# Attention loop of a transformer layer: the order of TensorE's work in the eight slots of a unit, and v placed by halves

## What was changed

TensorE's list in a unit is put in another order. The two k projections go from the slots 6 and 7 of the even unit to the slot 0 of the odd one. The value products keep the slots 1, 3, 5 and 7: their last group is no longer split over the slots 0 and 1 in odd units, and group 1 moves from slot 6 to slot 5, group 2 stays in slot 7. Logits and output projection move from slot 5 to slot 6, the halves of v from the slots 2 and 4 to 4 and 6. v is copied from PSUM by halves, and `v_placed` and `projected_v` count halves. ScalarE takes the scaled inputs before the second exponential, and the first part of q, the two halves of v and the second part of q each an exponential later; `norm_again` goes behind the eighth. VectorE takes the input statistics in odd units only; the output statistics, the priorities and the mask go one or two places later, into the next unit, and the residual addition and the logits' maximum half a slot later. GpSimd's list and the DMA issues are not touched.

```diff
@@ -494,7 +494,7 @@
                 pe.wait_ge(xh_ready, upto(p))
                 pe.wait_ge(xg_ready, upto(min(p, OPEN) - 1))
                 if p > OPEN:
-                    pe.wait_ge(v_placed, p)
+                    pe.wait_ge(v_placed, 2 * p)
             for t in (2 * half, 2 * half + 1):
                 last = nc.tensor.transpose(banks(p)["x"][:, t * P:(t + 1) * P], xh[:, p % 2, t], c["ident"][:])
             if half == 1:
@@ -509,15 +509,16 @@
                 if what == "k":
                     pe.wait_ge(rest_k if p < OPEN else rest_q, upto(p - 1) if p < OPEN else upto(p))
                 if what == "v":
-                    wait(pe, v_placed if p < OPEN else rest_k, p if p < OPEN else upto(p))
+                    wait(pe, v_placed if p < OPEN else rest_k, 2 * p if p < OPEN else upto(p))
+            if half == 1 and what == "v" and p > OPEN:
+                pe.wait_ge(v_placed, 2 * p + 1)
             bank = banks(p)[what]
             w = c["wqkv"][:, kind(p)]
             if what == "v":
                 for t in (2 * half, 2 * half + 1):
                     last = nc.tensor.matmul(bank[:, t * D:(t + 1) * D], xg[:, t * P:(t + 1) * P], w[:, 2 * D:3 * D],
                                             start=True, stop=True)
-                if half == 1:
-                    last.then_inc(projected_v, 1)
+                last.then_inc(projected_v, 1)
             elif what == "q":
                 last = nc.tensor.matmul(bank[:, half * S:(half + 1) * S], w[:, 0:D], xg[:, half * S:(half + 1) * S],
                                         start=True, stop=True)
@@ -561,7 +562,7 @@
                 if n == 0:
                     pe.wait_ge(rest_k, upto(0))
                 if n == 2:
-                    pe.wait_ge(v_placed, OPEN)
+                    pe.wait_ge(v_placed, 2 * OPEN)
 
             keys = slice(qt * P, (qt + 1) * P) if is_local(u) else slice(0, S)
             half = slice(HALF * e, HALF * e + KMAX)
@@ -602,7 +603,7 @@
 
             if q == 0 and kt == 0:
                 wait(pe, oT_ready, u)
-                pe.wait_ge(v_placed, u // 2 + 1)
+                pe.wait_ge(v_placed, u + 1)
             if kt == 0:
                 pe.wait_ge(exp_done, 16 * u + 4 * q + 4)
             n = P if is_local(u) else S
@@ -677,20 +678,18 @@
                 if first is not None:
                     turn_x(first, 0)
                     turn_x(first, 1)
-                elif there(u - 1):
-                    p_v(u - 1, 3, 0)
+                if second is not None:
+                    project_in(second, "k", 0)
+                    project_in(second, "k", 1)
             if hp == 1:
                 if there(u - 1):
-                    if first is not None:
-                        p_v(u - 1, 3, 0)
+                    p_v(u - 1, 3, 0)
                     p_v(u - 1, 3, 1)
                 if routes(u - 3):
                     pe.wait_ge(y_ready, min(u - 1, U))
                     pe.wait_ge(logits_read, batch(u - 3) + 1)
                     count_tokens(u - 3)
             if hp == 2:
-                if second is not None:
-                    project_in(second, "v", 0)
                 if first is not None:
                     project_in(first, "q", 0)
                 if there(u - 1):
@@ -711,6 +710,10 @@
                         pe.wait_ge(mT_ready, u + 1)
                     turn_max(u + 1)
             if hp == 4:
+                if second is not None:
+                    project_in(second, "v", 0)
+                if first is not None:
+                    project_in(first, "q", 1)
                 if there(u + 1):
                     pe.wait_ge(mT_ready, u + 2)
                 elif not there(u - 1) and routes(u - 3):
@@ -719,27 +722,19 @@
                     turn_oN(u - 1)
                 if routes(u - 2):
                     turn_x1(u - 2)
-                if second is not None:
-                    project_in(second, "v", 1)
-                if first is not None:
-                    project_in(first, "q", 1)
-            if hp == 5:
+            if hp == 5 and there(u):
+                p_v(u, 1, 0)
+                p_v(u, 1, 1)
+            if hp == 6:
                 if routes(u - 2):
                     logits(u - 2)
                 if there(u - 1):
                     project(u - 1)
-            if hp == 6:
-                if there(u):
-                    p_v(u, 1, 0)
-                    p_v(u, 1, 1)
-                if first is not None:
-                    project_in(first, "k", 0)
-            if hp == 7:
-                if there(u):
-                    p_v(u, 2, 0)
-                    p_v(u, 2, 1)
-                if first is not None:
-                    project_in(first, "k", 1)
+                if second is not None:
+                    project_in(second, "v", 1)
+            if hp == 7 and there(u):
+                p_v(u, 2, 0)
+                p_v(u, 2, 1)
 
         pe.wait_ge(first_loaded, 16 * len(needed_first))
         turn_first(0)
@@ -783,7 +778,7 @@
         pe.wait_ge(exp_done, 16 * U)
         pe.wait_ge(max_done, 16 * U)
         pe.wait_ge(oT_ready, U)
-        pe.wait_ge(v_placed, NPAIR)
+        pe.wait_ge(v_placed, 2 * NPAIR)
         tail.tensor(pe)
 
     @block.scalar
@@ -791,7 +786,7 @@
         def scale_shift(p, h=None):
             act.wait_ge(xT_ready, upto(p, 1 if h is None else h))
 
-            wait(act, projected_v, p)
+            wait(act, projected_v, 2 * p)
             k = 2 * kind(p)
             nc.scalar.activation(xg[:, columns(h)], banks(p, h)["x"], ACT.Identity, scale=c["ln"][:, k:k + 1],
                                  bias=c["ln"][:, k + 1:k + 2]).then_inc(xg_ready, 1)
@@ -826,7 +821,7 @@
 
         def place_v(p, h):
 
-            act.wait_ge(projected_v, p + 1)
+            act.wait_ge(projected_v, 2 * p + (h + 1 if p > OPEN else 2))
             wait(act, v_cleared, 3)
             if p >= OPEN:
                 wait(act, pv_done, 4 * (2 * p + h + 1 - VBUF))
@@ -834,8 +829,7 @@
             dst = vp[:, (2 * p + h) % VBUF].rearrange("p k (u g j) w -> p (k u) g j w", g=2, j=4)
             for g in range(2):
                 last = nc.scalar.copy(dst[:, :, g, :, 16 * g:16 * g + DH], src[:, :, g])
-            if h == 1:
-                last.then_inc(v_placed, 1)
+            last.then_inc(v_placed, 1)
 
         def copy_bv():
             act.wait_ge(later_loaded, 16 * len(needed_later))
@@ -906,10 +900,10 @@
                 exponential(u, 0)
             if second is not None:
                 first_part_k(second)
+            if first is not None:
+                scale_shift(first)
             if there(u):
                 exponential(u, 1)
-            if first is not None:
-                scale_shift(first)
             if routes(u - 3):
                 copy_counts(u - 3)
             if there(u - 1):
@@ -932,26 +926,26 @@
                 exponential(u, 4)
             if there(u - 1) or routes(u - 2):
                 copy_turned(u)
+            if there(u):
+                exponential(u, 5)
             if first is not None:
                 first_part_q(first)
             if second is not None:
                 place_v(second, 0)
             if there(u):
-                exponential(u, 5)
+                exponential(u, 6)
             if second is not None:
                 place_v(second, 1)
-            elif routes(u - 2):
-                norm_again(u - 2)
-            if there(u):
-                exponential(u, 6)
-            if first is not None:
-                second_part_q(first)
-            if second is not None and routes(u - 2):
+            if second is None and routes(u - 2):
                 norm_again(u - 2)
             if there(u):
                 exponential(u, 7)
+            if first is not None:
+                second_part_q(first)
             if routes(u - 2):
                 gate_exp(u - 2)
+            if second is not None and routes(u - 2):
+                norm_again(u - 2)
 
         act.dma_start(block_q[:], blockq_in).then_inc(mask_loaded, 16)
         act.dma_start(block_k[:], blockk_in).then_inc(mask_loaded, 16)
@@ -1144,51 +1138,51 @@
             early = second + 2 if second is not None and second + 2 < NPAIR else None
             late = first + 1 if first is not None and first + 1 < NPAIR else None
             at = (hp, e)
-            if at == (0, 0) and routes(u - 3):
-                top_priority(u - 3)
-            if at == (0, 1) and routes(u - 3):
+            if at == (0, 0):
+                if routes(u - 3):
+                    priorities(u - 3)
+                if routes(u - 2):
+                    statistics(u - 2)
+            if at == (0, 1):
+                if routes(u - 3):
+                    top_priority(u - 3)
+                if routes(u - 2):
+                    mean_variance(u - 2)
+            if at == (1, 0) and routes(u - 3):
                 expert_mask(u - 3)
-            if at == (1, 0) and routes(u - 3):
```

(37 more changed lines are left out.)

## What the kernel has to compute

```python
def _mha(q, k, v, w_in, b_in, w_out, b_out, n_head):
    ...
    s = jnp.einsum('bqhd,bkhd->bhqk', qh, kh)
    a = jax.nn.softmax(s, axis=-1)
    o = jnp.einsum('bhqk,bkhd->bqhd', a, vh).reshape(B, Lq, D)
    return o @ w_out.T + b_out
...
xl = _layer_norm(x, ln_l_g, ln_l_b)
xg = _layer_norm(x, ln_g_g, ln_g_b)
...
return local + glb
...
x = _layernorm(x + _L0_attn_ref(x, ...), axis=-1)
x = _layernorm(x + _L0_ffn_ref(x, ...), axis=-1)
```

## Where the time went without the edit

| what | value |
|---|---|
| time, median of 3 runs | 693.2 us |
| span of the profiled execution | 709.5 us |
| TensorE busy | 620.1 us (87%) |
| VectorE busy | 560.8 us (79%) |
| ScalarE busy | 482.7 us (68%) |
| GpSimd busy | 445.7 us (63%) |
| chain that ended last | TensorE 68%, ScalarE 12%, DMA 6%, VectorE 5% |
| input transpositions of two pairs in turn, start | 300.39 us and 328.63 us |

### One profiled run, no edit

The page is one execution under the profiler, slowest core; times in us unless marked ns, Lnnn a source line. Parts: engine busy times, 40 slices in busy tenths (PEclk is TensorE's granted clock), DMA queues, the critical chain, the costliest instruction groups (busy, mean ns, idle before and its releaser), DMA issues.

```text
span 709.5 us, 18732 instructions
## 1 busy us (share of the span) xinstructions
PE 620.1 (87%) x6430; PEld 358.4 (51%) x6430; DVE 560.8 (79%) x1722; ACT 482.7 (68%) x1110; POOL 445.7 (63%) x813
## 2 busy tenths in 40 slices
PE   3478799999999999999999999999998279999992
PEld 2344554555554554455545544544443147677772
DVE  7566699999999999899999998989962106776775
ACT  2226568888888888888888888887887244444530
POOL 5513234668787787787877877666666603445455
PEclk9657899999999999999999999999999579999997
DMA  5785989868658747676477466664311023333411
GB/s 114 157 208 150 230 213 228 224 167 159 163 121 200 177 106 207 163 147 161 123 164 183 100 161 173 120 159 92 67 36 26 30 61 87 102 106 97 122 56 37
DMA packets 143959, 95.70 MB, mean 135 GB/s; under 512 B 11884, under 2 KB 139717, under 8 KB 143864
## 3 DMA queue, kind: packets, MB, share of 16 engines
q1 hardware_dynamic: 138728, 85.82, 51.3%
q0 software_dynamic: 4096, 7.81, 3.6%
q10 hardware_dynamic: 1040, 0.87, 0.5%
HBM read 47.70 MB, written 45.74 MB: 132 GB/s over the span
## 4 chain that ended last, share of the span: by engine, by line
PE 68%; ACT 12%; DMA 6%; DVE 5%; issue 5%; SPq 2%; POOL 2%; another core or an unknown queue 0%; ACTq 0%; POOLq 0%; DVEq 0%
PE ps_b L586 15%; PE ps_o L613 15%; ACT prob L850 8%; PE ps_a L1504 8%; PE ps_b L1498 4%; PE ps_a L568 4%; PE ps_f L527 3%; PE ps_m L631 2%; PE ps_a L1498 2%; PE ps_f L517 2%; PE ps_f L1498 2%; DVE mx L1056 2%; DMA out<-o 2%; PE ps_m L659 2%; DMA stack<-part 2%
## 5 line engine op out<-in xcount | busy, mean ns | idle before, releaser
L1056 DVE TENSOR_REDUCE mx<-ps_a 128x2 f32<-128x512 f32 (+1 forms) x576 | 358.7, 651 | 48.9 <-PE ps_a L568 47.0
L850 ACT ACTIVATE prob<-ps_b 128x512 f32<-128x512 f32 (+1 forms) x576 | 302.9, 586 | 66.0 <-PE ps_b L586 64.6
L586 PE MATMUL ps_b<-qs,ks 59*128 59x256 bf16 (+1 forms) x1152 | 187.7, 269 | 23.8 <-ACT prob L850 14.6
L568 PE MATMUL ps_a<-ks,qs 56*128 56x256 bf16 (+1 forms) x1152 | 186.0, 272 | 10.8 <-DMA ks<-stack 6.5
L613 PE MATMUL ps_o<-prob,vp 128*32 128x256 f32 (+1 forms) x2304 | 152.5, 376 | 0.0
L586 PEld LDWEIGHTS ps_b<-qs,ks 59*128 59x128 bf16 x1152 | 76.7, 95 | 118.5 <-ACT prob L850 64.0
L1648 POOL DMA_INDIRECT out<-res,dest x64 | 62.3, 974 | 78.5 <-DVE res L1621 62.6
L1351 POOL DMA_INDIRECT routed<-row,slot x64 | 67.1, 1049 | 34.7 <-issue 31.3
L613 PEld LDWEIGHTS ps_o<-prob,vp 128*32 128x32 f32 x2304 | 57.8, 109 | 52.6 <-issue 32.0
L568 PEld LDWEIGHTS ps_a<-ks,qs 56*128 56x128 bf16 x1152 | 74.3, 96 | 19.4 <-DVE mx L1056 8.0
L1504 PE MATMUL ps_a<-w_sb,prob 128*128 128x128 f32 x512 | 59.7, 275 | 2.1 <-ACT prob L1556 2.1
(11 more groups left out here) (155 smaller groups left out, 1023.8 us busy)
## 6 DMA issues: line engine op xcount, KB each, us to landing
stack<-part SPq DMA_DIRECT2D x36, 384.0 KB, 3.6
qs<-stack SPq DMA_DIRECT2D x72, 192.0 KB
ks<-stack SPq DMA_DIRECT2D x72, 192.0 KB
stack<-part SPq DMA_DIRECT2D x36, 256.0 KB, 3.6
stack<-part SPq DMA_DIRECT2D x36, 128.0 KB, 4.5
routed<-empty SPq DMA_DIRECT2D x8, 520.0 KB, 5.0
rows_sb<-routed SPq DMA_DIRECT2D x16, 260.0 KB, 2.9
xt<-x SPq DMA_DIRECT2D x16, 256.0 KB, 2.9
```

The lines of the kernel that those rows point to most:

```text
L568: ins = nc.tensor.matmul(ps_a[:, n % 3, qt * S:qt * S + keys.stop - keys.start], qs[half, b, hp, qt * P:(qt + 1) * P], ks[half, b, hp, key ...
L586: ins = nc.tensor.matmul(ps_b[:, 1 - e, kt * n:(kt + 1) * n], ks[half, u % STACKS, hp, kt * P:(kt + 1) * P], qs[half, u % STACKS, hp, quer ...
L850: nc.scalar.activation(prob[:, hp, half * n:(half + 1) * n], ps_b[:, half, 0:n], ACT.Exp).then_inc(exp_done, 1)
L1056: nc.vector.reduce_max(mx[:, u % 2, :, col], ps_a[:, n % 3].rearrange("p (t k) -> p t k", t=2)[:, :, 0:k], axis=AX).then_inc(max_done, 1)
```

## Measured

New time over old: 1.0152, so slower.

The changed kernel takes 703.6 us (median of 4 runs, 701.6 to 704.4) against 693.1 us: 1.0152 times the time before, with a 95% interval of 1.0128 to 1.0175. It is slower by 10.5 us.

The account below looks back on a forecast made before the run. TensorE was taken to set the pace in the attention loop; 0.99 - 0.4, about 0.6 us a period, less something for k, say 0.45, over about 15 periods gives 6 to 7 us of 693.2: 687 us, range 679 to 696.

Parts of the forecast that it names:

- A stop of TensorE of 0.99 us at the end of every odd unit: Attention loop: TensorE stops for ScalarE's exponential as an odd unit ends; most of the 0.99 us was expected to go.
- k moved out of the long last slots of the even unit feeds ScalarE better: Attention loop: two k projections, 0.70 us each, leave slots that starve ScalarE for the odd unit's short first slot.
- counted cost of 0.4: Transposition of the maxima: a new wait of about 0.4 us a period, behind GpSimd's later split, set against the gain.
- The statistics come 1.2 us later, against a slack of 1.09 us at the transposition of the maxima: Output statistics move into the next unit, about 1.2 us later; GpSimd's split had ended 1.09 us before TensorE's transposition.
- the strongest way to a slower kernel: Odd unit waits for GpSimd's late split, ScalarE for k: 1.3 us a period against 0.99, 698 us; slower overall 0.21.
- the gain expected from value products that no longer stand in neighbouring slots: Attention loop: TensorE's stop stood behind two slots ending in value products; separating them should help remove it; no own size.

## Review

### Why the prediction was wrong

The main cause: the change takes the output statistics from the last slot of a unit into the first slot of the next, and GpSimd, which begins its list of a unit with them, then starts 1.23 us later, counted from the input transpositions of the even unit, and finishes the split of the row maxima too late for TensorE. TensorE waits for it in every unit (7.6 us in 25 waits between 150 and 500 us, none before), and ScalarE behind it (17.4 instead of 8.2 us). The later statistics alone, put into the kernel before, made it 2.37% slower (710.2 us). The changed kernel loses less, 1.52%; its move of k, alone, is a gain of 0.57%. In the changed kernel, taking the statistics half a slot forward brought 703.6 down to 695.9 us, and leaving them and putting the split ahead of other work on GpSimd brought it to 696.4 us.

Point by point:

- *A stop of TensorE of 0.99 us at the end of every odd unit would mostly go.* This is the step that failed first. The stop was in the one traced execution and not in the kernel as timed: a second trace of the same program has a period of 27.01 instead of 28.24 us, and the stop, there 14 times in 350 us, does not occur in it. The traced span, 709.5 us, stood 16 us above the measured 693 us, and the forecast did not ask why. There was no 0.99 us to win.
- *k moved out of the long last slots of the even unit feeds ScalarE better.* Right, but the size that was counted came from the stop. With k moved alone the kernel took 689.5 us, 0.57% less, 0.29 us a period; ScalarE's wait for scores fell from 25.8 to 14.5 us in 350. With 0.29 us in the place of 0.99 us, and the counted cost of 0.4, the forecast's sum would already have been a small loss.
- *The statistics come 1.2 us later, against a slack of 1.09 us at the transposition of the maxima.* Right: GpSimd's list started 1.23 us later, and the slack had been 1.05 us in the even and 0.98 us in the odd unit of the second trace. This chain was named, and named again as the strongest way to a slower kernel, at 698 us.
- *That costs about 0.4 us a period.* This is the second term that failed: the cost was put at about half its size. The later statistics alone lengthened the period of the kernel before from 27.01 to 27.80 us, by 0.79. The 0.4 does not follow from the two figures of the slack either, as 1.2 less 1.09 is 0.11 us in a unit. In the change, TensorE's direct wait alone was 7.6 us in 12.6 periods, 0.6 us a period, and ScalarE's wait for the turned maxima grew by 9.2 us, 0.7 us a period. The estimate also counted only units with projections; the last units without them went from 12.4 to 13.05 us, 3.4 us of the loss.
- *Left out: VectorE's part.* The change puts all input statistics into the odd unit, half of them (0.47 us) ahead of the work of VectorE that TensorE's transposition of the maxima waits for. With the split ahead on GpSimd the odd unit stayed at 14.45 us; with that half back in the even unit it took 14.06 us and the kernel 694.1 us, 1.0007 times the time before, which is no measurable loss.

What stays open is why the change, with both causes mended, only ends level with before and not at the 689.5 us that k alone gave. ScalarE's wait for the second half of v (8.4 us in 12 times between 150 and 500 us) is a candidate. Another is the second normalization on ScalarE, which the change moves behind the odd unit's last exponential: with statistics, logits and output projection put back, GpSimd waited for it instead, 24.0 us in 12 times. Neither was timed alone, and nor was the gain expected from value products that no longer stand in neighbouring slots.

The Trainium skill, Perfetto Trace Analysis, section Identifying the Most-Contended Engine, takes the engine with the highest occupancy for the one to optimize first, with other measures in place of occupancy for TensorE and DMA. Among the three other engines the trace here disagrees: of the 50 us from 300 to 350 us after the change GpSimd was busy 42.52 us, less than VectorE with 47.98 and ScalarE with 43.57, and yet its share of the chain that ended last was 28%, that of VectorE 14% and that of ScalarE 3%.

### What to carry to other kernels

Compare the span of a traced execution with the measured times before taking a wait from it: a gap of 2% was worth more than the whole change. When several engines are nearly full, follow each moved operation to the engine that waits for it and compare the delay with the slack at the next reader, in every kind of unit; an engine that is idle 15% of the time can still come onto the chain, because its list is served in order. And a good part of a change can be hidden in a bad one: here the move of k was worth 0.6% by itself.

### What the runs showed of the hardware

Two executions of the same program differed in steady state, not in a single event: in one, TensorE's signals came late at the same two places of every period, 1.2 to 1.7 us after the recorded ends of its matmuls at the end of the odd unit and 0.9 us after those of the value products at the end of the even one, and the period was 28.24 us; in the other, no signal of the loop came over 0.5 us late and it was 27.01 us. The granted clock was 1.00 in these stretches of both. The recorded end of a matmul therefore doesn't show such a stop; the start of its reader does (scores recorded to 325.91 us, read from 327.16 us). This agrees with the Trainium skill, Perfetto Trace Analysis, section Per-instruction lifecycle, which says that TensorE's end in a profile is estimated from the instruction's size and an SBUF delay and is "a model, not a measurement".
